# Causal mask of an attention stage: one 128-row bf16 matmul a head in place of two 64-row ones

## The diff under test

The mask of the second attention becomes one 128x128 bf16 identity times one 128x128 mask matrix, one matmul for each head, on all 128 rows of the array; the score matmuls stay on the two 64-row tiles. Both matrices are built on GpSimd at the start of the stage; the 256 KB mask input, its load and its rounding on VectorE go away.

```diff
         if causal:
-            masks_f = m.sb("masks_f", [P, 4, P])
-            masks = m.sb("masks", [P, 4, P], BF16)
+            ident_b = m.sb("ident_b", [P, P], BF16)
+            rmask = m.sb("rmask", [P, P], BF16)
...
-            if causal:
-                sp.dma_start(masks_f[:, :, :], masks_in.rearrange("p (a k) -> p a k", a=4)).then_inc(s_msk, 16)
...
-                for a in range(2 if causal else 0):
-                    for u in range(2):
-                        half = slice(u * P // 2, (u + 1) * P // 2)
-                        pe.matmul(out[:, u, c * P:W], masks[half, a, :], masks[half, 2 + a, :],
-                                  start=(a == 0), stop=False, skip_group_check=True)
+                for u in range(2):
+                    if causal:
+                        pe.matmul(out[:, u, c * P:W], ident_b[:, :], rmask[:, :], start=True, stop=False, skip_group_check=True)
                 for u in range(2):
                     rows = slice(u * P // 2, u * P // 2 + QK)
                     last = pe.matmul(out[:, u, 0:W], qs[r][rows, p, c * P:(c + 1) * P], ks[r][rows, p, 0:W],
...
-                dve.wait_ge(s_msk, 16)
-                dve.tensor_copy(masks[:, :, :], masks_f[:, :, :]).then_inc(s_mskb, 1)
...
+                pool.tensor_copy(ident_b[:, :], ident[:, :]).then_inc(s_pool, 1)
+                pool.memset(rmask[:, :], 0.0).then_inc(s_pool, 1)
+                pool.wait_ge(s_pool, done + 2)
+                pool.affine_select(rmask[:, :], rmask[:, :], [[-1, P]], ALU.is_ge, NEG, base=0, channel_multiplier=1).then_inc(s_pool, 1)
```

More of the change, by code:

```diff
@@ L263, in _, with attend @@
                 batch(b)
-def attend(nc, stage, qd, kd, v, masks_in, causal, o):
+def attend(nc, stage, qd, kd, v, causal, o):
     NB = 6
@@ L302, in attend @@
         s_kset = [m.sem(f"k_rows_set{e}") for e in range(2)]
-        s_msk = m.sem("masks_in")
-        s_mskb = m.sem("masks_rounded")
         s_ld = [m.sem(f"loaded{g}") for g in range(NB)]
@@ L349, in maxima_in @@
                 for u in range(2):
-                    sp.dma_start(qs[i % NB][u * P // 2 + QK:u * P // 2 + QKM, :, :].bitcast(F32),
+                    base = u * P // 2 + QK
+                    sp.dma_start(qs[i % NB][base:base + 2, :, :].bitcast(F32),
                                  mrow[i % 2][u * 4 * KC:(u + 1) * 4 * KC, :]).then_inc(s_ml[i % NB], 16)
@@ L439, in _ @@
             pe.wait_ge(s_set, 1)
-            if causal:
-                pe.wait_ge(s_mskb, 1)
             for i in range(2):
@@ L555, in _ @@
             pool.affine_select(ident[:, :], ident[:, :], [[-1, P]], ALU.not_equal, 1.0, base=0, channel_multiplier=1).then_inc(s_pool, 1)
-            pool.wait_ge(s_pool, done + 1)
+            done += 1
+            pool.wait_ge(s_pool, done)
+            if causal:
+                pool.tensor_copy(ident_b[:, :], ident[:, :]).then_inc(s_pool, 1)
+                pool.memset(rmask[:, :], 0.0).then_inc(s_pool, 1)
+                pool.wait_ge(s_pool, done + 2)
+                pool.affine_select(rmask[:, :], rmask[:, :], [[-1, P]], ALU.is_ge, NEG, base=0, channel_multiplier=1).then_inc(s_pool, 1)
+                pool.wait_ge(s_pool, done + 3)
             pool.sem_inc(s_set, 1)
@@ L1695, in constants @@
                            np.arange(P)[:, None] + 1], axis=1).astype(np.float32)
[L1698 to L1704, removed]
 def program(nc, a, out):
@@ L1721, in program @@
     project(nc, "p0", a["x"], a["w0"], (a["bcol"], a["bv"]), (a["cos"], a["sin"]), ident, qd, kd, v)
-    attend(nc, "a0", qd, kd, v, None, False, o)
+    attend(nc, "a0", qd, kd, v, False, o)
     with ExitStack() as ctx:
@@ L1747, in program @@
     clear_semaphores(nc)
-    attend(nc, "a1", qd, kd, v, a["masks"], True, o)
+    attend(nc, "a1", qd, kd, v, True, o)
     with nc.sbuf_tensor("logits1", [P, TILES * E1], F32) as logits1:
@@ L1784 @@
         "table": constants(),
-        "masks": causal_masks(),
         "spread": np.repeat(np.eye(B * NH, dtype=np.float32), HD, axis=1),
```

## The computation

```python
qkv = einsum('bsd,od->bso', x, w_project)          # 16 heads of 16
att = einsum('bhqd,bhkd->bhqk', q, k) / sqrt(16)
att = where(k > q, -1e9, att)                      # causal
att = softmax(att, axis=-1)
out = einsum('bhqk,bhkd->bhqd', att, v)
```

## Baseline

| | before |
|---|---|
| median of 3 runs | 1248.38 us (1248.22 to 1262.25) |
| profiled execution: its own time | 1252.58 us |
| profiled execution: span | 1250.8 us |
| TensorE busy | 976.4 us (78%) |
| VectorE / ScalarE / GpSimd busy | 621.4 / 461.0 / 436.7 us |
| mask matmuls (L391) | 512, 66.5 us, 751.2 to 957.9 us of the span |

### Its profile

The page is one execution under the profiler, slowest core; times in us unless marked ns, Lnnn a source line. Parts: engine busy times, 40 slices in busy tenths (PEclk is TensorE's granted clock), DMA queues, the critical chain, the costliest instruction groups (busy, mean ns, idle before and its releaser), DMA issues. The chain is left out here.

```text
span 1250.8 us, 18466 instructions
## 1 busy us (share of the span) xinstructions
PE 976.4 (78%) x5864; PEld 618.3 (49%) x5865; DVE 621.4 (50%) x1148; ACT 461.0 (37%) x1036; POOL 436.7 (35%) x670
## 2 busy tenths in 40 slices
PE   8739999996712888888145718999999695999996
PEld 4413333333602666666123305555554264899996
DVE  4468888823547344444245516444443163544444
ACT  2207888870104233333011102454454203544442
POOL 4814555542200555555477211222222113700000
PEclk9958999996756899999667765565566585999998
DMA  6777655208440344446546569344520427300000
GB/s 188 252 119 111 114 107 101 45 28 239 131 189 2 102 135 134 135 134 132 156 134 208 183 166 142 77 94 87 91 50 26 147 87 227 129 17 1 17 17 17
DMA packets 103812, 139.71 MB, mean 112 GB/s; under 512 B 27872, under 2 KB 67424, under 8 KB 103520
## 3 DMA queue, kind: packets, MB, share of 16 engines
q1 hardware_dynamic: 95088, 107.70, 34.1%
q0 software_dynamic: 7680, 20.98, 6.6%
q10 hardware_dynamic: 976, 10.16, 2.5%
HBM read 85.85 MB, written 52.43 MB: 111 GB/s over the span
## 5 line engine op out<-in xcount | busy, mean ns | idle before, releaser
L529 DVE TENSOR_REDUCE a_mx<-a_pS 128x2 f32<-128x1024 f32 (+3 forms) x256 | 257.4, 1024 | 148.3 <-PE a_pS L395 147.0
L505 ACT ACTIVATE a_pt<-a_pST 128x512 f32<-128x512 f32 (+3 forms) x512 | 236.8, 514 | 149.6 <-PE a_pST L411 145.3
L395 PE MATMUL a_pS<-a_k,a_q 48*128 48x512 f32 (+3 forms) x512 | 153.5, 518 | 26.9 <-DMA a_vr<-v 19.7
L411 PE MATMUL a_pST<-a_q,a_k 50*128 50x512 f32 (+3 forms) x512 | 162.3, 527 | 8.4 <-ACT a_pt L505 8.3
L411 PEld LDWEIGHTS a_pST<-a_q,a_k 50*128 50x128 f32 x512 | 83.3, 232 | 135.8 <-ACT a_pt L505 73.1
L577 POOL TENSOR_SCALAR_AFFINE_SELECT a_pt<-a_pt 128x512 f32<-128x512 f32 x128 | 81.3, 635 | 151.9 <-ACT a_pt L505 147.5
L416 PE MATMUL a_pO<-a_pt,a_v 128*32 128x512 f32 (+3 forms) x1024 | 126.1, 573 | 1.8 <-POOL a_pt L577 1.4
L1188 POOL DMA_INDIRECT e_xin<-x,e_cur x96 | 94.0, 979 | 75.7 <-POOL e_cur L1185 48.9
L1624 DVE TENSOR_TENSOR f_h_low<-f_h,f_h_high 128x512 fp32r<-128x512 f32 x64 | 51.8, 810 | 98.7 <-ACT f_h_high L1571 98.7
L395 PEld LDWEIGHTS a_pS<-a_k,a_q 48*128 48x128 f32 x512 | 81.6, 259 | 34.9 <-issue 21.0
L391 PE MATMUL a_pS<-a_masks 64*128 64x128 bf16 x512 | 66.5, 304 | 31.5 <-DMA a_vr<-v 28.5
(11 more groups left out here) (187 smaller groups left out, 1562.5 us busy)
## 6 DMA issues: line engine op xcount, KB each, us to landing
expert_rows<-e_yout SPq DMA_DIRECT2D x24, 512.0 KB, 3.2
a_q<-q_parts SPq DMA_DIRECT2D x64, 128.0 KB, 4.2
a_k<-k_parts SPq DMA_DIRECT2D x64, 128.0 KB, 4.4
attended<-a_o SPq DMA_DIRECT2D x32, 256.0 KB, 2.1
moe_gate_up<-gate_up ACTq DMA_DIRECT2D x1, 6144.0 KB, 18.9
a_q<-q_parts SPq DMA_DIRECT2D x64, 64.0 KB, 4.5
a_k<-k_parts SPq DMA_DIRECT2D x64, 64.0 KB, 4.4
a_vr<-v SPq DMA_DIRECT2D x32, 128.0 KB, 4.9
```

The source lines that it names most:

```text
L395: last = pe.matmul(out[:, u, 0:W], qs[r][rows, p, c * P:(c + 1) * P], ks[r][rows, p, 0:W], start=not causal, stop=True, skip_group_check=c ...
L411: last = pe.matmul(pST[(n + u) % 3][:, lo:T], ks[r][rows, p, c * P:(c + 1) * P], qs[r][rows, p, lo:T], start=True, stop=True)
L505: act.activation(pt[c][:, j, lo:T], pST[n % 3][:, lo:T], ACT.Exp, scale=SCALE).then_inc(s_exp, 1)
L529: dve.tensor_reduce(mx[i % 2][:, :, p * KC + c], out[:, :, 0:W], AX.X, ALU.max).then_inc(s_mx, 1)
```

## A guess before measuring

TensorE, mostly at half clock, was taken to bound the second attention: 128 pairs x 0.30 us add 38 us, the dropped load and rounding save about 1 us, giving 1286 us, range 1260 to 1312; lost full-clock spells might add up to 10.

## Timing with the edit

Run time went up by 2.7%.

| | before | after |
|---|---|---|
| median | 1252.8 us (1248.22 to 1262.25, 4 runs) | 1288.03 us (1286.79 to 1290.77, 4 runs) |
| ratio, with its 95% interval | | 1.0274 [1.0203, 1.0346] |
| profiled execution: span | 1250.8 us | 1287.2 us |
| mean granted clock | 0.796 | 0.775 |

The account below looks back on a forecast made before the run.

Parts of the forecast that it names:

- TensorE bounds the second attention, at half clock: Second attention: TensorE busy without gap at clock 0.50 but for short spells, VectorE and ScalarE each under half the time.
- Half the mask matmuls, but no fewer columns in a row, so no gain: Masks of each pair: two whole-array matmuls replace four on paired tiles, but 2 x 128 columns follow each other either way.
- A change of shape and back costs 0.30 us a pair: Around each pair's masks: 0.17 us entering 128 rows and 0.13 us leaving, read at the value product.
- All 128 pairs pay it: 38 us: Second attention: 16 groups of 8 pairs each pay 0.30 us, 128 x 0.30 = 38 us in all.
- The full-clock stretches may go, for up to 10 us: Second attention: its few full-clock spells may disappear, for up to 10 us more.
- The mask load and its rounding, which go away, are worth about 1 us: Before the first matmul: removing the mask load and its rounding saves about 1 us.
- The sum, 1286 us: Whole kernel: 1286 us expected, range 1260 to 1312 us; slower by over 2% given 0.68.
- Rival: whole-array masks lift the clock, about 1226 us: Second attention reaches clock 1.00, some 205 us becoming about 163, half the 38 us paid; less likely, faster by over 2% 0.15.

## Afterwards

### Why the prediction came out near, and which steps did not

The shape of the mask matmuls, 128 rows between score matmuls on 64-row tiles, is the main cause of the 35 us. With the masks put back on the two 64-row tiles and all else of the change left in, the kernel took 1253.07 us, 1.0027 [0.9991, 1.0062] of the kernel before. The second attention runs through 16 groups of four heads, and in each group through four chunks of keys with two pairs of heads in each. The loss has two parts: two changes of tile shape a pair, there and back, at half clock, some 23 us (1.50 us in each of 16 groups, 24 us by that count, 22.9 us by the two traces), and stretches at full clock that the second attention no longer gets, 11.6 us. The remaining 1.9 us of the 36.4 us between the two profiles lie outside the stage's groups and are not tied to the change.

- **TensorE bounds the second attention, at half clock.** It held: after the change TensorE was busy 30.00 of each 30.00 us from 780 to 990 us, at a granted clock of 0.50, and a group grew by what its pairs grew, 1.50 us. The prediction also read VectorE and ScalarE as each busy less than half the time. That is so over the stage before (103.1 and 97.5 of 210 us), but not in its stretch from 830 to 840 us, mostly at full clock (5.89 and 5.47 of 10 us), where TensorE waited for ScalarE (0.17 and 0.50 us).
- **Half the mask matmuls, but no fewer columns in a row, so no gain.** Nothing speaks against it: no pair became shorter, and each pair that waits for nothing else became longer, 1.33 us against 1.05.
- **A change of shape and back costs 0.30 us a pair.** It was read where the kernel before already changes its shape, at the value product: 0.17 us for entering and 0.13 for leaving. Measured it is 0.28 us (1.33 against 1.05). The size was right.
- **All 128 pairs pay it: 38 us.** This step failed: it cost 22.9 us. Five of the eight pairs of a group pay 0.28 us, one pays 0.10, and two pay nothing, because the delay of a chunk's first pair takes up a wait of its second pair, for a buffer that ScalarE's exponential has to free. A group grew by 1.50 us, not 2.4. With the 128-row masks in the first pair of each chunk alone a group took 15.01 us at half clock against 14.63, in the second pair alone 15.74: 0.38 and 1.11 us more, although both have the same number of shape changes.
- **The full-clock stretches may go, for up to 10 us.** They went, and cost 11.6 us, but they stood outside the sum.
- **The mask load and its rounding, which go away, are worth about 1 us.** No such gain showed: the first mask matmul came at 753.8 us, against 751.2 before, and the profile puts its wait down to the same DMA load, of the values, in both.
- **The sum, 1286 us.** That it came so near to the 1288.03 us measured is luck: one term was 15 us too large, and another of nearly that size, the lost stretches at full clock, was left out.
- **Rival: whole-array masks lift the clock, about 1226 us.** Its price was read from a stretch whose clock was 0.84 on average, and so stands for less than the full clock. It did not come: four runs of the kernel after lie between 1286.79 and 1290.77 us, with mean clocks of 0.771 to 0.775 over the span. But it was close at hand. With each 128-row mask added twice the clock rose to 1.00 and stayed in the profiled run, and three of four runs took 1228.92 to 1239.68 us, less than the 1254.04 us of the kernel before beside them, with all shape changes still paid; the fourth took 1273.17 us. The prediction's reason against it, that the changes of shape leave the array idle more, fits the direction of the change but was not tried by itself; what exactly decides whether the clock rises was not isolated.

One thing stays open: what decides when the clock rises. With the masks on 128 rows in the second pair of each chunk alone, five runs of one kernel took from 1237.06 to 1280.14 us. Of two of them there are profiles: in that of 1237.06 us the clock rose some 100 us into the second attention and stayed up for 82 us, in that of 1271.97 us it rose only some 200 us into it. That the clock of the kernel after does not rise in the second attention is what one profile and the mean clocks of four runs show, not more. So the 11.6 us, the loss of the full-clock stretches, go with the shape of the masks (they came back when it was undone), but why is not shown.

### What to carry to other kernels

Read the price of a change of tile shape from a place where the kernel already makes one (0.28 us a round trip here at half clock, with weight loads that could not run ahead), but multiply it only by the places where nothing else is waited for: follow one period of the trace pair by pair. Where a stage is bound by TensorE at half clock, put the clock into the sum as a term of its own, count the stretches at either level, and time several runs, since its worth is far larger than that of the instructions: with each 128-row mask added twice, a group took 17.51 us at half clock and 10.94 us at full clock. Distances between two marks of the timeline, here one small matmul that stands once in each group, test a theory to a hundredth of a microsecond where total times spread by ten.

### What the hardware did unexpectedly

After the change TensorE stood at half clock while the profile shows it busy without a gap: 30.00 of 30.00 us at 0.50. Adding work to the kernel before raised the clock: with each mask added a second time on the 64-row tiles, a group of four heads went from 14.63 us at half clock to 10.11 us at full clock, and the kernel from 1249.12 to 1202.95 us. The Trainium skill, page "TensorE: Matmul & The Clock Gate", section "What's actually happening", says that a monitor sets the clock by how busy TensorE has been recently, and that activity releases the throttle. The two kernels with each mask added twice, on 64 or on 128 rows, agree with it: their clock rose to 1.00. The busy share of the profile did not foretell the level, though: it was 30.00 of 30.00 us at 0.50, and 9.66 of 10.00 us at 1.00 with the masks twice on 64 rows.

In the five kernels whose clock rose in the second attention (before, masks put back on 64 rows, 128 rows in the second pair alone, and the two with masks added twice), it rose at nearly the same place of a group, 3.1 to 3.7 us after the start of the longest value product (128x512, 1.93 us at half clock), and not in every group. In the kernel before it fell again in the next group, after TensorE had waited for ScalarE twice, 0.17 and 0.50 us:

```profile
837.29 0.50 PE L411 MATMUL a_pST<-a_q,a_k 50*128 50x512 f32 x1 [0.17 <-ACT a_pt L505]
...
839.96 0.69 PE L411 MATMUL a_pST<-a_q,a_k 50*128 50x384 f32 x1 [0.50 <-ACT a_pt L505]
```

With the masks added twice on 64 rows the wait at the second place was 0.28 us, and with 128-row masks in the second pair of each chunk alone the two waits were 0.17 and 0.27 us; in both the clock stayed up. So the longer second wait goes with the fall, but that it is the cause was not tried by itself.
